# Feed-forward, attention and output in one block, and the halves of q and k stored once

## The diff under test

- Feed-forward, attention and output become one function with one block, and their SBUF tensors are placed by hand, one on another where the lifetimes allow it.
- The last step of the feed-forward (one tile) is taken apart: it uses other banks, the first three groups' q and k are loaded during it, and 32 of the first group's 48 items stand between its products, on TensorE and on VectorE.
- Wo and x are loaded and Wo is turned within the last groups of attention, and the first context tiles are turned ahead of the last weighted sum.
- In the projections each half is stored once (two stores for each of 20 tiles, where there were three) from three buffers; attention loads the half that it wants twice in two transfers, so 8 loads to a group instead of 4.
- In the first layer the work of VectorE ahead of the first chunk is put in another order, some of it moves within the first chunk's loop, the gate's small tiles lie in PSUM, and the gate of the last chunk uses three banks instead of one.

```diff
+        def gate_bank(c, t):
+            return bank[:, 0] if c + 1 < CHUNKS else bank[:, (0, 2, 3, 0)[t]]
...
+                if c + 1 < CHUNKS and t >= 1:
                     act.wait_ge(x1_ready, c * TPC + t)
-                act.activation(bank[:, 0], moe[:, t], ACT.Silu).then_inc(gate_ready, 1)
+                if c + 1 == CHUNKS and t == 3:
+                    act.wait_ge(x1_ready, c * TPC + 1)
+                act.activation(gate_bank(c, t), moe[:, t], ACT.Silu).then_inc(gate_ready, 1)
...
-            second_biases()
-            masks(0)
+            statistics(2)
             dve.wait_ge(row_ps, 1)
             for b in range(B):
                 dve.tensor_copy(bias_row[:, b, 0:2 * NB], bank[:, 4, 0:2 * NB])
                 dve.tensor_copy(bias_row[:, b, 2 * NB:QB].rearrange("p (h d) -> p h d", h=HKV),
                                 bank[:, 4, 2 * NB:QB].rearrange("p (d h) -> p h d", h=HKV))
             dve.drain()
-            statistics(2)
             projected(0, 0)
+            second_biases()
             projected(0, 1)
             low_part_w1(0)
+            projected(0, 2)
+            masks(0)
+            projected(0, 3)
             token_logits(1)
-            projected(0, 2)
-            projected(0, 3)
...
+                sp.wait_ge(q_out[r % HALVES], (r // HALVES + 1) * 32)
                 sp.sem_inc(q_free, 1)
...
-                    for n, part in enumerate(parts):
-                        sp.dma_start(dst[:, n, :, u * CH:u * CH + CH], part[:, r % 2].bitcast(F32)).then_inc(q_out[r % 2], 16)
-                    if r > 0:
-                        stored(r - 1)
+                        dst = k_scr[b * HKV:b * HKV + HKV]
+                    for n, part in enumerate((qh, ql)):
+                        sp.dma_start(dst[:, n, :, u * CH:u * CH + CH], part[:, r % HALVES].bitcast(F32)).then_inc(q_out[r % HALVES], 16)
+                    if r >= HALVES - 1:
+                        stored(r - HALVES + 1)
...
+                if r >= HALVES:
+                    act.wait_ge(q_free, r - HALVES + 1)
+                act.activation(qh[:, r % HALVES], qs[:, r % 2], ACT.Copy).then_inc(qh_ready, 1)
...
+        def gate_slot(s, b, u, n):
+            return slot(s, u, n) if s < LAST else 0 if isinstance(b, int) and b * 2 + u == 0 else 1
...
+        def spare_bank(number):
+            return spare[number % 2 if number < NI else number % SPARE]
+        def freed(number):
+            return number - 1 if number < NI else number if number < NI + SPARE else number - SPARE + 1
...
+            def load(n):
+                u = n % STACKS
+                for par in range(2):
+                    first = par * PART
+                    keys = k_scr[n].rearrange("c d t -> (c d) t")
+                    queries = q_scr[n * HG:n * HG + HG].rearrange("(i p) c d t -> p (c d) i t", p=2)[par]
+                    sp.dma_start(kst[u][first + D:first + 3 * D, par].bitcast(F32), keys).then_inc(qk_in[u], 16)
+                    sp.dma_start(kst[u][first:first + D, par].bitcast(F32), keys[0:D]).then_inc(qk_in[u], 16)
+                    sp.dma_start(qst[u][first:first + 2 * D].bitcast(F32), queries).then_inc(qk_in[u], 16)
+                    sp.dma_start(qst[u][first + 2 * D:first + 3 * D].bitcast(F32), queries[0:D]).then_inc(qk_in[u], 16)
...
+            for n in range(STACKS):
+                sp.wait_ge(cleared, n + 1)
+                load(n)
+            maxima(0)
+            for n in range(NG - 1):
+                maxima(n + 1)
+                if n + STACKS < NG:
+                    sp.wait_ge(st_ps, n * NC + NC)
+                    load(n + STACKS)
+                if n == NG // 2:
+                    sp.wait_ge(vst_ready, NG // 2)
+                    sp.dma_start(wn, Wo.rearrange("(o p) e -> p o e", p=P)).then_inc(wo_in, 16)
+                if n >= NG // 2 and n < NG // 2 + CHUNKS:
+                    c = n - NG // 2
+                    sp.dma_start(x1[:, c * TPC:c * TPC + TPC], x1v[:, c]).then_inc(x_in, 16)
+            for t in range(TILES):
+                sp.wait_ge(out_ready, t + 1)
+                sp.dma_start(outv[:, t], x1[:, t]).then_inc(y_out[t % 2], 16)
...
+        @block.vector
+            dve.wait_ge(const_in, 48)
+            clear(0)
+            product(LAST, 0, 0, 0)
+            clear(1)
+            clear(2)
+            for q in range(1, CHUNKS):
+                first = (q - 1) * 12 - 8
+                for i in range(4 if q > 1 else 0):
+                    items(first + 2 * i)
+                product(LAST, q // 2, q % 2, 0, lambda: items(first + 8))
+                gather(LAST, (q - 1) // 2, (q - 1) % 2, range(0, 2))
+                items(first + 10)
+                gather(LAST, (q - 1) // 2, (q - 1) % 2, range(2, 4))
+            items(BESIDE - 4)
+            gather(LAST, 1, 1, range(0, 2))
+            items(BESIDE - 2)
+            gather(LAST, 1, 1, range(2, 4))
+            for s in range(BESIDE, NI):
+                item(0, s, s)
+            maxima(0, NI)
+            for s in range(EARLY):
+                item(1, s, NI + 1 + s)
+            for n in range(NG):
+                for c in range(NC):
+                    for number, task, s in todo(n, c):
...
+                    if n == NG - 1 and c - 2 in WO_STEPS:
+                        turn_weights(WO_STEPS.index(c - 2))
+            low_part(0)
+            low_part(1)
+            normalize(NG - 1, 1, TAIL)
+            dve.wait_ge(x_in, 16 * CHUNKS)
+            for t in range(TILES):
+                finish(t)
+                if t + 2 < TILES:
+                    low_part(t + 2)
...
         @block.tensor
+            def turn_weights(o):
+                if o == 0:
+                    pe.wait_ge(wo_in, 16)
+                    pe.wait_ge(spare_free, TAIL)
+                if o >= SPARE:
+                    pe.wait_ge(wo_lo, o - SPARE + 1)
...
+            pe.wait_ge(const_in, 48)
+            gate_up(LAST, 0, 0, 0)
+            for q in range(1, CHUNKS):
+                first = (q - 1) * 12 - 8
+                if q == 1:
+                    gate_up(LAST, 0, 1, 0)
+                else:
+                    gate_up(LAST, q // 2, q % 2, 0, beside=lambda i: items(first + 2 * i))
+                down(LAST, (q - 1) // 2, (q - 1) % 2, 0, beside=lambda i: items(first + 8 + 2 * i))
+            down(LAST, 1, 1, 0, beside=lambda i: items(BESIDE - 4 + 2 * i))
+            for s in range(BESIDE, NI):
+                item(0, s, s)
+            pe.wait_ge(acc_ready, CHUNKS * TPC * len(STEPS) + 1)
+            maxima(0, NI)
+            for s in range(EARLY):
+                item(1, s, NI + 1 + s)
...
+            for n in range(NG):
+                for c in range(NC):
+                    scores(n, c)
+                    part = list(todo(n, c))
+                    run(n, c, part[:1])
+                    if c > 1 and c % 2 == 1:
+                        weighed(n, c // 2 - 1)
+                    elif c == 1 and n > 0:
+                        weighed(n - 1, NU - 1)
+                    run(n, c, part[1:])
+                    if n == NG - 1 and c in WO_STEPS:
+                        turn_weights(WO_STEPS.index(c))
+            turn_context(0)
+            turn_context(1)
+            weighed(NG - 1, NU - 1)
+            project(0)
+            turn(NG - 1, 1, TAIL)
+            for t in range(1, TILES):
+                if t + 1 < TILES:
+                    turn_context(t + 1)
+                project(t)
...
+    q_scr = nc.dram_tensor("q_scr", [B * HKV * G, 2, D, T], F32).ap()
+    k_scr = nc.dram_tensor("k_scr", [B * HKV, 2, D, T], F32).ap()
...
```

More of the change, by code:

```diff
@@ L1147, in _, with beside, tasks, layer1_rest @@
             turn_values(CHUNKS - 1)
-def layer1_ffn(nc, qw_gu, qw_d, hot_gu, hot_d, sd, zd, lane_shift, s_gu_scr, z_gu_scr, xth, xtl, acc):
+HG = G
+QB = T // P
+HALF = T // CH
+QPH = CH // P
+PART = 3 * D
+M_ROW = 2 * PART
+STACKS = 3
+UNITS = [(0, k) for k in range(QPH)] + [(1, k) for k in (0, 4, 5, 6, 7, 1, 2, 3)]
+NU, NC = len(UNITS), 2 * len(UNITS)
+HEAD = 3
+ITEMS = [(h, q, at, min(CH, (q + 1) * P - at)) for h in range(HG) for q in range(QB) for at in range(0, (q + 1) * P, CH)]
+NI = len(ITEMS)
+TURN_MAXIMA = 19
+TURN_FIRST_HALF = 10
+LOADED = 8 * 16
+LEAST = -3.0e38
+SPARE = 3
+BESIDE = 32
+def beside(c):
+    cost = [w + 96 for *_, w in ITEMS]
+    upto = lambda x: sum(sum(cost[:s + 1]) <= sum(cost) * x / NC + 1e-6 for s in range(len(ITEMS)))
+    at = (c - TURN_MAXIMA) % NC
+    return range(upto(at), upto(at + 1))
+EARLY = beside(NC - 1).stop
+def tasks(ahead):
+    out = []
+    for c in range(NC):
+        if c < TURN_MAXIMA and ahead >= 1:
+            out += [(c, "items", s) for s in beside(c)]
+        if c == HEAD - 1:
+            out.append((c, "turn the group before", None))
+        if c == TURN_FIRST_HALF:
+            out.append((c, "turn half", None))
+        if c >= TURN_MAXIMA and ahead >= 2:
+            out += [(c, "early", s) for s in beside(c)]
```

(155 more changed lines are left out.)

793 lines of the change are left out of this document (286 added, 507 removed).

## What the kernel has to compute

```python
x = L0_attn_x
xn = _layernorm(x, axis=-1)
s = _L0_attn_ref(xn, ...)        # per token, 32 query and 8 key heads of 16
g = _silu(_L0_ffn_ref(xn, ...))  # 3 experts, top 2 of them
x = x + s * g
x = x + s * g
xn = _layernorm(x, axis=-1)
s = _L1_attn_ref(xn, ...)        # 32 query heads on 8 key heads of 16, causal, rotary
g = _silu(_L1_ffn_ref(xn, ...))  # 512 -> 2 * 1376 -> 512, w = sc[g] * (wq - (zq[g] + 1))
x = x + s * g
```

## Where the time went without the edit

| | us |
|---|---|
| median of 3 runs (lowest, highest) | 1578.92 (1576.87, 1580.47) |
| the profiled execution: time, span | 1579.7, 1578.0 |
| PE busy | 1368.8 (87%) |
| DVE busy | 1082.8 (69%) |
| ACT busy | 617.5 (39%) |
| one masked item on DVE (L1674, x512) | 0.504 |
| one plain item on DVE (L1677, x256) | 0.687 |
| PE busy in the attention window 1220 to 1240 (granted clock 1.00) | 19.94 of 20.00 |
| one copy or turn of a 128x512 tile on ACT (L1888, L1893) | 0.60 |

### One profiled run, no edit

How to read it: one execution, slowest core, us unless ns; L and a number is a source line. 1 busy time by engine, 2 the same in 40 slices (tenths; PEclk the granted TensorE clock), 3 DMA queues, 4 the chain that set the end, 5 groups by cost and what they waited for, 6 DMA issues and landing times. The chain is left out here.

```text
span 1578.0 us, 21144 instructions
## 1 busy us (share of the span) xinstructions
PE 1368.8 (87%) x6642; PEld 937.2 (59%) x6642; DVE 1082.8 (69%) x2491; ACT 617.5 (39%) x859; POOL 334.0 (21%) x387
## 2 busy tenths in 40 slices
PE   3778898954885499999999986999999999999968
PEld 3556675743663377777777753555555555555447
DVE  6787978784563555555554437888888888888247
ACT  3643654533331011111111110466666566666622
POOL 2654565622221000000000000122221222122211
PEclk9989999987898699999999985799999999999979
DMA  6002200005443100000100004021112211220042
GB/s 227 30 1 80 81 0 27 27 0 179 157 156 132 51 20 21 20 21 20 30 12 15 5 0 99 2 59 34 32 32 49 44 32 31 42 52 2 2 155 86
DMA packets 47104, 81.48 MB, mean 52 GB/s; under 512 B 8676, under 2 KB 16180, under 8 KB 47012
## 3 DMA queue, kind: packets, MB, share of 16 engines
q1 hardware_dynamic: 45022, 78.67, 17.2%
q10 hardware_dynamic: 1990, 1.68, 0.3%
HBM read 55.80 MB, written 24.26 MB: 51 GB/s over the span
## 5 line engine op out<-in xcount | busy, mean ns | idle before, releaser
L1654 ACT ACTIVATE f_prob<-f_bank 128x1024 f32<-128x1024 f32 (+3 forms) x384 | 301.9, 810 | 187.6 <-PE f_bank L1751 183.6
L1674 DVE CUSTOM_DVE_ANT_0 f_bank<-f_bank,f_mask 128x128 f32<-128x128 f32 (+3 forms) x512 | 247.6, 504 | 67.6 <-PE f_bank L1733 54.6
L1733 PE MATMUL f_bank<-f_kst,f_qst 96*128 96x512 f32 (+3 forms) x768 | 270.9, 398 | 14.7 <-DMA f_qst<-q_scr 12.5
L1733 PEld LDWEIGHTS f_bank<-f_kst,f_qst 96*128 96x128 f32 x768 | 148.2, 197 | 161.7 <-DVE f_mx L1674 58.4
L1751 PE MATMUL f_bank<-f_qst,f_kst 98*128 98x512 f32 (+3 forms) x768 | 210.1, 357 | 1.2 <-ACT f_prob L1654 1.2
L1622 POOL TENSOR_SCALAR_AFFINE_SELECT f_prob<-f_prob 128x256 f32<-128x256 f32 x256 | 103.9, 406 | 434.5 <-ACT f_prob L1654 431.0
L1677 DVE TENSOR_REDUCE f_mx_first<-f_bank 128x1 f32<-128x512 f32 x256 | 175.8, 687 | 5.8 <-PE f_bank L1733 4.2
L1769 PE MATMUL f_bank<-f_prob,f_vst 128*32 128x512 f32 (+3 forms) x1536 | 164.5, 500 | 1.0 <-ACT f_prob L1654 0.9
L1339 ACT ACTIVATE d_hs<-d_bank 128x512 f32<-128x512 f32 (+1 forms) x44 | 26.3, 598 | 348.1 <-PE d_bank L39 348.1
L37 PE MATMUL d_bank<-xtl,d_wgh 128*128 (+1 forms) x352 | 143.2, 407 | 8.8 <-DMA d_zz<-z_gu_scr 8.8
L1751 PEld LDWEIGHTS f_bank<-f_qst,f_kst 98*128 98x128 f32 x768 | 130.2, 192 | 19.7 <-ACT f_prob L1654 9.3
(11 more groups left out here) (254 smaller groups left out, 2453.7 us busy)
## 6 DMA issues: line engine op xcount, KB each, us to landing
f_qst<-q_scr SPq DMA_DIRECT2D x32, 384.0 KB, 6.3
wst<-L_ffn_w SPq DMA_DIRECT2D x8, 1024.0 KB, 6.6
q_scr<-c_qh SPq DMA_DIRECT2D x32, 256.0 KB
f_kst<-k_scr SPq DMA_DIRECT2D x32, 192.0 KB, 5.3
d_qw<-L_ffn_qweight_gu SPq DMA_DIRECT2D x40, 128.0 KB, 2.6
xb<-L_attn_x SPq DMA_DIRECT2D x4, 1024.0 KB, 6.8
x_d<-xb SPq DMA_DIRECT2D x4, 1024.0 KB, 4.3
c_xb<-x_d SPq DMA_DIRECT2D x4, 1024.0 KB, 7.8
```

The lines of the kernel that those rows point to most:

```text
L1654: act.activation(prob[:, c // 2 % 2, c % 2 * 2:c % 2 * 2 + 2, lo:], score_bank[c % 2][:, :, lo:], ACT.Exp, scale=D ** -0.5).then_inc(exp_d ...
L1674: dve.tensor_tensor_reduce(sc, sc, mask[:, CH - w:CH], 1.0, LEAST, ALU.add, ALU.max, mx[:, u, h % 2, h // 2, q:q + 1]).then_inc(spare_free, 1)
L1733: pe.matmul(spare[v][:, 0:w], qst[0:M_ROW, u, h // 2, q * P:q * P + P], kst[0:M_ROW, u, h % 2, at:at + w], start=True, stop=True).then_inc ...
```

## Timing with the edit

The edit saved 4.7% of the run time.

The changed kernel takes 1503.75 us, the median of 4 runs (1502.83 to 1504.61), beside 1577.89 us before in the same session (1574.99 to 1580.47): a ratio of 0.953, 95% interval 0.9512 to 0.9549, or 74.1 us less. The profiled execution has a span of 1502.9 us (1578.0 before).

What follows compares the result with a forecast made beforehand. The prediction saw TensorE starving in three stretches, busy throughout attention between them. Projections 12, feed-forward's end 22, attention to output 20 and first layer 4 sum to 58 us: from 1578.9 to about 1521 us, between 1505 and 1541.

Steps and rivals of the forecast that it cites:

- the gain expected from a clock that isn't lost: Behind the last feed-forward step: 3 us more on top of the net 19 us, since the clock isn't lost.
- Around the last feed-forward step: Feed-forward's end: 11.6 us waiting and about 18 us items removed, at least 8 us products and some interlocking added; net 19 us.
- The output: Attention to output: nearly all of 19.8 us goes, 3 us come back in the last group, about 3 us clock saved; 20 us.
- The 3 us expected from the clock behind them: Attention to output: about 3 us of low clock saved, part of that stretch's 20 us.
- The projections: Projections: two stores and a third buffer remove 9.8 us TensorE idle, some 2 us of clock, and drain sooner; 12 us.
- The five steps of the feed-forward: Feed-forward steps before the last: no term in the prediction's sum, so a forecast gain of 0.
- The first layer: First layer's last chunk: gate waited three times, 6.0 us, for its single bank; with the reordering at the start, 4 us.
- Attention: Long attention stretch: TensorE is busy throughout and does the same work, so no change expected.
- The danger that the prediction named: Items lock VectorE and TensorE in order; attention loses 4 us a group, some 64 us over 16: 1585 us; chance of slower 0.02.

## Looking back

### Why the prediction was wrong

The prediction was 1521 us in a range of 1505 to 1541; 1503.75 us were measured. The direction was right, and each stage that was to gain did gain. Three terms of the sum were too small, the output's was too large, the pace of the feed-forward's products was taken as unchanged, and the gain expected from a clock that isn't lost did not come behind the last feed-forward step.

**The main cause of the gain** is the one block for feed-forward, attention and output. With the three blocks put back and everything else left changed, the kernel took 1551.86 us, 48.1 us more than with the one block. The parts of it, from the traces of before and after: 23.6 us from the first silu of the last feed-forward step to the first exponential, 20.4 us after the last exponential, 6.7 us in the feed-forward's pace, and 6.3 us lost in attention. With the projections alone put back it took 1524.57 us (20.8 more), with the first layer alone 1513.10 us (9.4 more). The three add up to 78.3 us for a gain of 74.1. Of the 4 us between, 0.8 are a longer wait at attention's head when there are three blocks and 8 loads to a group (12.4 us instead of 11.6); the rest was not followed.

**Around the last feed-forward step (forecast 19 us up to the first exponential and 3 behind it; measured 23.6 and none): the parts are others than those forecast.** The forecast took away the wait of 11.6 us for loads and about 18 us for 32 of attention's first 48 items, and added at least 8 us for the items' products beside the step and some interlocking. With the loads early and all 48 items still behind the step, the stretch was 75.1 us, where 87.0 were before and 63.4 with items beside it. The 11.9 us up to there are three parts. The wait for loads went, 11.6 us. The step itself became 10.7 us shorter, since TensorE waited for VectorE's additions once for 2.44 us instead of twice for 3.91 us, and its granted clock was 1.00 where its mean had been 0.86; the forecast had nothing for that. And the 48 items became 10.3 us slower (37.5 us instead of 27.2), which it had not either. That these two nearly cancel is luck. The moving of the items comes on top. In the changed kernel the first item behind the step's last product starts at 911.88 us, and the turn of the maxima at 927.25.

```profile
906.49 0.50 PE L37 MATMUL d_bank<-wdl,hh 96*128 96x512 f32 x1 [3.24 <-DVE acc L1601]
...
911.88 0.84 PE L1817 MATMUL d_bank<-kst,qst 96*128 96x512 f32 x2
...
927.25 0.37 PE L1830 MATMUL d_bank<-ident,mx 128*32 128x128 f32 x1 [1.36 <-DVE mx L1641]
```

So 22.1 us of items went from behind the step (37.5 to 15.4 us), and the step grew by 10.4 us (30.1 to 40.5 us): 11.7 us, where 18 less 8 and some interlocking were forecast, about 7. The 3 us for a clock that isn't lost did not come. TensorE still waits for VectorE in this stretch (3.24 us at one addition to acc, above, then item by item), and the granted clock falls as before:

```profile
900.00:905.00 5.00, 3.24 (x16) 2.39 (x14) 4.98 (x14) 1.92 (x2) 0.00 (x0) 1.00 0.00 0
905.00:910.00 5.00, 3.52 (x10) 2.86 (x11) 2.08 (x6) 0.00 (x0) 0.00 (x0) 0.71 0.00 0
910.00:915.00 5.00, 3.84 (x9) 2.31 (x8) 3.89 (x11) 0.00 (x0) 0.00 (x0) 0.50 0.00 0
```

The last number but two is the granted clock. It stays at 0.50, which is 1.2 GHz, until between 941 and 942 us, 6 to 7 us into the exponentials; before, it stayed down for 7 to 8 us of them.

**The output (forecast 23 us after the last exponential and 3 given back ahead of it, 20 in all; measured 20.4 and 3.8, 16.6 in all): right in mechanism, too large.** The 19.8 us in which TensorE stood between last weighted sum and first projection are gone, as forecast. The 3 us expected from the clock behind them came to about 1: from the first projection to the end pass 55.6 us instead of 56.7. In the last group, from the last maxima to the last exponential, 33.3 us pass instead of 29.5. Wo is turned there, and the clock was at 0.50 for 6.8 us of it (1426 to 1433 us), which it was not before. The windows from 1410 us after:

```profile
1410.00:1420.00 10.00, 8.33 (x52) 3.47 (x53) 1.05 (x4) 8.01 (x10) 0.81 (x2) 1.00 0.01 2
1420.00:1430.00 10.00, 8.68 (x54) 4.42 (x53) 0.85 (x3) 6.02 (x10) 3.54 (x9) 0.80 0.01 2
```

**The projections (forecast 12 us; measured 20.9): the term that failed most.** The mechanism was right: the activation that makes a high half of q or k waits for a store to land before it may write into the buffer again, and fewer stores and a third buffer take that wait away. The place was cut too small: the term was read from TensorE's idle time in two windows of 20 us, 460 to 500 us, the end of the stage. The stage goes over four chunks of 512 tokens, and the starts of the low halves, which VectorE makes from the high ones, show what each gained:

| | before, us | after, us | gained, us |
|---|---|---|---|
| first chunk, to the next chunk's first low half | 393.8 to 426.6 | 384.7 to 409.3 | 8.2 |
| second | 426.6 to 452.0 | 409.3 to 433.4 | 1.3 |
| third | 452.0 to 480.8 | 433.4 to 456.5 | 5.7 |
| fourth, to its last low half | 480.8 to 498.2 | 456.5 to 470.9 | 3.0 |

The third and fourth chunk with the 3.4 us gained behind them are 12.1 us, close to the 12 that were forecast (0.7 us were lost ahead of the first low half). The first chunk, with 8.2 us the largest gain, was left out. There the reload of 1 MB of x shares the queue with the stores. The timeline of before:

```profile
401.55 4.28 SPq L898 DMA_DIRECT2D q_scr<-c_qh x2
...
403.86 0.63 ACT L983 ACTIVATE c_qh<-c_qs 128x512 fp32r<-128x512 f32 x1 [5.91 <-SPq L878]
...
411.09 0.63 ACT L983 ACTIVATE c_qh<-c_qs 128x512 fp32r<-128x512 f32 x1 [6.11 <-SPq L878]
...
411.75 0.69 DVE L1090 TENSOR_TENSOR c_ql<-c_qs,c_qh 128x512 fp32r<-128x512 f32 x1 [4.84 <-ACT c_qh L983]
412.36 1.28 DVE L1057 TENSOR_TENSOR xtl<-c_bank,xth 128x512 fp32r<-128x512 f32 x2
...
413.69 0.79 PE L37 MATMUL c_bank<-xtl,c_wth 128*128 128x512 f32 x1 [7.43 <-DVE xtl L1057]
```

The activation waits 6.11 us for the stores of a buffer, the last of which was issued from 401.55 us on. VectorE waits 4.84 us for the activation before it makes the low half, and only then, at 412.36 us, the next chunk's low parts (xtl); TensorE waits 7.43 us for those. It then runs at half clock:

```profile
410.00:420.00 10.00, 6.31 (x18) 4.99 (x19) 6.80 (x15) 3.31 (x6) 0.23 (x1) 0.52 0.51 168
```

The prediction had the total of these waits, 37.8 us over the stage, and priced only those at its end. The Trainium skill, TensorE: Matmul & The Clock Gate, section HAM oscillation, describes the same pattern, a wait for data after which the next products start at the lower clock; the trace agrees, with 0.52 in the window after the wait of 7.43 us. The Trainium skill, DMA: Bandwidth & Descriptors, section Two DMAs through the same engine are not ordered, says that the data has landed once the completion semaphore has its full increment. The kernel frees a buffer by that semaphore; by the trace the activation went on 9.5 us after the issue of the buffer's last store (401.55 to 411.09 us). With a third store put back and the three buffers kept, the kernel took 1515.97 us, 12.2 more than the changed one, and 8.6 less than with two buffers. In the profiles the stage is 9.8 and 9.3 us apart, so the third store and the third buffer are worth about 10 us each. Whether it is the store's bytes or the one more issue was not separated.

**The five steps of the feed-forward (forecast 0; measured 6.7 us): not seen at all.** The prediction treated the products as the same work at the same pace. The hand placement moved the feed-forward's own tensors from 32 bytes past a multiple of 64 to multiples of 128, and a product of the high part of x with a 128x128 tile of the gate and up weights (wgh, wgl) fell from between 397 and 399 ns to 391 ns. With the tensors moved 32 bytes on and nothing else changed, the five steps took 362.2 us again (356.3 in the changed kernel, 363.0 before), and the kernel took 1511.52 us, 7.8 more.

**The first layer (forecast 4 us; measured 9.8): undersized.** The term was read from one row, 6.0 us of waits for the gate's single bank. In the traces the last sum of the experts starts 7.2 us earlier (346.1 and 338.9 us), and from there to the last addition of the gate pass 5.5 us instead of 8.0: 2.4 us. With the first layer alone put back the kernel took 9.4 us more. So the single bank, whose waits fell from 6.0 to 1.5 us, is the smaller part. The larger one lies ahead of it, where the work of VectorE was put in another order; that the order is its cause, and how much each of the edits is worth, was not tried apart.

**Attention (forecast no change within it; measured 2.6 us slower from the first maxima to the last): open.** 483.6 us instead of 481.0. With three blocks it was 480.6, with four loads to a group 484.0, with the feed-forward's tensors moved 484.0. So it comes with the one block, and neither from the 8 loads nor from those tensors; whether from attention's own placement or from its form was not tried. The danger that the prediction named, 4 us lost in each of the 16 groups, came out at 0.2 us a group.

### What to carry to other kernels

A barrier between stages costs the drain of one, the first load of the next and the work that has no partner at its head; price each of the three from the timeline, and look for the stage in whose shadow they fit. When a run agrees with a forecast total, add up its parts too: two of them can cancel, as the shorter step and the slower items did here. When a wait stands in the trace with a total, follow all of its occurrences to the engine that bounds the stage, not those of the window that one happens to look at. When tensors are placed anew, compare the mean of the same product by form before and after: a few ns on a thousand products is a term of the sum.

### What the runs showed of the hardware that was not expected

- Where the feed-forward's own tensors start changes TensorE's pace. At 32 bytes past a multiple of 64, products of the high part of x with a 128x128 stationary tile of the gate and up weights took 397 to 399 ns in the profile, at a multiple of 128 they took 391; over five steps that made 363.0 and 356.3 us. The streamed operand lay in the same place in both. The weight loads' own records don't differ (189 or 190 ns). The products of the down weights did not follow: with both of their operands moved by 32 bytes, two of their three groups took 391 and 390 ns where they had taken 390 and 389, and the third took 399 where it had taken 396. So the start of the stationary operand alone does not explain it. Whether it is something in those tiles, or VectorE's writes of them beside the products, was not separated. The Trainium skill, SBUF — State Buffer, section Operand start alignment, asks of a float32 operand a start at a multiple of 4 bytes, as a matter of what is legal; both places meet that, and the pace differs all the same.
- The clock was at 0.50 for 6.8 us in attention's last group, where TensorE was busy 8.3 and 8.7 of 10 us in the windows from 1410 us. In the same group before it was busy 8.7 to 8.8 of 10 us (1465 to 1495 us) and kept 1.00. Why it fell was not tried.
